# Top-2 expert choice on VectorE: max and max_index in place of the pairwise comparison

## The edit

The pairwise comparison of the eight softmax numerators (256 numbers in each partition, in six instructions) goes. Instead `max` sorts the eight logits of a token, and `max_index` finds the places of the sorted values, one call of each for each of the 4 row tiles; the first two places are compared with the expert numbers 0 to 7, and the two masks added. The division by the softmax sum is now a step of its own. The largest logit comes from `max` too, and ScalarE's exponential waits for the subtraction alone and not for the bank of logits to be free. GpSimd prepares the expert numbers where it prepared the mask of ties.

```diff
--- before.py
+++ after.py
@@ -143,7 +143,8 @@
         minus_half = sb("minus_half", [P, NT])
         minus_one = sb("minus_one", [P, NT])
         eps_row = sb("eps_row", [P, NT])
-        before = sb("before", [P, E, E])
+        expert_int = sb("expert_int", [P, E], mybir.dt.int32)
+        expert_no = sb("expert_no", [P, E])
         gains = sb("gains", [P, 4])
         gain_m = sb("gain_m", [P, 1])
         gain_f = sb("gain_f", [P, 1])
@@ -219,13 +220,15 @@
         assert 2 * TOK == NT * D and MC * D <= 3 * NT * D
         zm_h = sb("zm_h", [P, KH, TOK], F32R)
         zm_l = sb("zm_l", [P, KH, TOK], F32R)
-        lmax = sb("lmax", [P, NT])
         pexp = sb("pexp", [P, NT, E])
         psum_e = sb("psum_e", [P, NT])
         pinv = sb("pinv", [P, NT])
 
-        beats, ties = (flat(1, c)[:, 0:NT * E * E].rearrange("p (r e f) -> p r e f", r=NT, e=E) for c in (5, 6))
+        best = sb("best", [P, NT, E])
+        best_no = sb("best_no", [P, NT, E], mybir.dt.uint32)
+        picked = sb("picked", [P, NT, 2, E])
         ranks = sb("ranks", [P, NT, E])
+        shares = sb("shares", [P, NT, E])
         combine = sb("combine", [P, E, NT])
 
         combT_sb = flat(0, 6)[0:NT * E, 0:P]
@@ -265,6 +268,7 @@
             sem("q_done"), sem("p_done"), sem("ev_set"), sem("num_set"), sem("den_set"), sem("dinv_set"), sem("yw_set"))
         lmax_set, pexp_set, route_chain, combine_set, combT_out = (
             sem("lmax_set"), sem("pexp_set"), sem("route_chain"), sem("combine_set"), sem("combT_out"))
+        logits_seen = sem("logits_seen")
         rows_kept, sums_half, rows_half = sem("rows_kept"), sem("sums_half"), sem("rows_half")
         comb_in = [sem(f"comb_in{n}") for n in range(2)]
         up_full, tanh_done, gated_one, gated, weighted, hid_h_set, hid_l_set, down_done, sums_free = (
@@ -940,7 +944,7 @@
                 nc.scalar.activation(logitsT, bank[:, 0:P], ACT.Copy).then_inc(free_of("W", "route"), 1)
 
             def route(t):
-                wait_taken(act, t, "W", "logits")
+                act.wait_ge(lmax_set, t.count("W", 1, 1))
                 nc.scalar.activation(pexp[:], pexp[:], ACT.Exp).then_inc(pexp_set, 1)
 
             def squash(t, chunk):
@@ -1143,10 +1147,9 @@
             nc.gpsimd.memset(eps_row[:], EPS)
             nc.gpsimd.iota(pos_no[:], [[-1, S]], base=0, channel_multiplier=0).then_inc(pos_zero, 1)
             nc.gpsimd.memset(ident[:], 0.0).then_inc(ident_zero, 1)
-            nc.gpsimd.memset(before[:], 1.0).then_inc(ident_zero, 1)
+            nc.gpsimd.iota(expert_int[:], [[1, E]], base=0, channel_multiplier=0).then_inc(ident_zero, 1)
             pool.wait_ge(ident_zero, 2)
-            nc.gpsimd.affine_select(out=before[:], in_=before[:], compare_op=ALU.is_gt, fill=0.0, base=0,
-                                    pattern=[[1, E], [-1, E]], channel_multiplier=0).then_inc(consts_set, 1)
+            nc.gpsimd.tensor_copy(expert_no[:], expert_int[:]).then_inc(consts_set, 1)
             nc.gpsimd.affine_select(out=ident[:], in_=ident[:], compare_op=ALU.not_equal, fill=1.0, base=0,
                                     pattern=[[-1, P]], channel_multiplier=1).then_inc(consts_set, 1)
             pool.wait_ge(pos_zero, 1)
@@ -1482,25 +1485,27 @@
 
                     step[0] += 1
                     ins.then_inc(route_chain, 1)
-                    dve.wait_ge(route_chain, t.count("W", 7, step[0]))
-
-                chained(nc.vector.tensor_reduce(lmax[:], scores, AX.X, ALU.max))
-                nc.vector.tensor_tensor(pexp[:], scores, lmax[:].unsqueeze(2).broadcast_to([P, NT, E]), ALU.subtract).then_inc(free_of("W", "logits"), 1)
+                    dve.wait_ge(route_chain, t.count("W", 5, step[0]))
+
+                dve.sem_inc(logits_seen, 1)
+                for r in range(NT):
+                    last = nc.vector.max(best[:, r], scores[:, r])
+                chained(last)
+                nc.vector.tensor_tensor(pexp[:], scores, best[:, :, 0:1].broadcast_to([P, NT, E]), ALU.subtract).then_inc(lmax_set, 1)
+                for r in range(NT):
+                    last = nc.vector.max_index(best_no[:, r], best[:, r], scores[:, r])
+                last.then_inc(free_of("W", "logits"), 1)
+                wait_taken(dve, t, "W", "logits")
+                chained(nc.vector.tensor_tensor(picked[:], best_no[:, :, 0:2].unsqueeze(3).broadcast_to([P, NT, 2, E]),
+                                                expert_no[:].unsqueeze(1).unsqueeze(1).broadcast_to([P, NT, 2, E]), ALU.is_equal))
                 dve.wait_ge(pexp_set, t.count("W", 1, 1))
-                mine = pexp[:].unsqueeze(3).broadcast_to([P, NT, E, E])
-                other = pexp[:].unsqueeze(2).broadcast_to([P, NT, E, E])
-                nc.vector.tensor_reduce(psum_e[:], pexp[:], AX.X, ALU.add)
-                nc.vector.tensor_tensor(beats[:], other, mine, ALU.is_gt)
-                chained(nc.vector.tensor_tensor(ties[:], other, mine, ALU.is_equal))
-                chained(nc.vector.tensor_tensor(ties[:], ties[:], before[:].unsqueeze(1).broadcast_to([P, NT, E, E]), ALU.mult))
-                chained(nc.vector.tensor_tensor(beats[:], beats[:], ties[:], ALU.add))
-                nc.vector.reciprocal(pinv[:], psum_e[:])
-                chained(nc.vector.tensor_reduce(ranks[:], beats[:], AX.X, ALU.add))
-                chained(nc.vector.tensor_scalar(ranks[:], ranks[:], 1.5, None, ALU.is_lt))
-                chained(nc.vector.tensor_tensor(ranks[:], ranks[:], pexp[:], ALU.mult))
+                nc.vector.tensor_tensor(ranks[:], picked[:, :, 0], picked[:, :, 1], ALU.add)
+                chained(nc.vector.tensor_reduce(psum_e[:], pexp[:], AX.X, ALU.add))
+                chained(nc.vector.reciprocal(pinv[:], psum_e[:]))
+                chained(nc.vector.tensor_tensor(shares[:], pexp[:], pinv[:].unsqueeze(2).broadcast_to([P, NT, E]), ALU.mult))
                 if t.on["M"]:
                     wait_taken(dve, t, "M", "combT")
-                nc.vector.tensor_tensor(combine[:].rearrange("p e r -> p r e"), ranks[:], pinv[:].unsqueeze(2).broadcast_to([P, NT, E]), ALU.mult).then_inc(combine_set, 1)
+                nc.vector.tensor_tensor(combine[:].rearrange("p e r -> p r e"), ranks[:], shares[:], ALU.mult).then_inc(combine_set, 1)
 
             def turn(t):
                 first, t1 = t.fixed and t.i == 0, Turn(1, NB, True)
```

## The computation

```python
probs = jax.nn.softmax(xf @ router_w, axis=-1)            # 4096 x 8
topk_vals, topk_ids = jax.lax.top_k(probs, 2)             # ties go to the lower expert number
combine = jnp.zeros((N, E)).at[jnp.arange(N)[:, None], topk_ids].add(topk_vals)
gated = silu(einsum('nd,edf->enf', xf, w_gate))
up = einsum('nd,edf->enf', xf, w_up)
y = einsum('enf,efd->end', gated * up, w_down)
routed = einsum('ne,end->nd', combine, y)
out = x + tanh(g_ffn[1]) * (shared(xf) + routed)
```

## Baseline

| what | value |
|---|---|
| median of 3 runs | 749.77 us (749.05 to 750.68) |
| span of the profiled execution | 749.5 us, on the one core |
| mean granted clock of TensorE | 0.995 of full speed |
| TensorE busy (matmuls) | 711.2 us, 95% of the span |
| VectorE busy | 517.8 us, 69% |
| ScalarE busy | 362.2 us, 48% |
| GpSimd busy | 331.3 us, 44% |

### Its profile

The page is one execution under the profiler, slowest core; times in us unless marked ns, Lnnn a source line. Parts: engine busy times, 40 slices in busy tenths (PEclk is TensorE's granted clock), DMA queues, the critical chain, the costliest instruction groups (busy, mean ns, idle before and its releaser), DMA issues.

```text
span 749.5 us, 13056 instructions
## 1 busy us (share of the span) xinstructions
PE 711.2 (95%) x4612; PEld 591.8 (79%) x4612; DVE 517.8 (69%) x926; ACT 362.2 (48%) x693; POOL 331.3 (44%) x345
## 2 busy tenths in 40 slices
PE   7998988999999999999999999999999999898896
PEld 6786777788878888788877888787877888687786
DVE  3878396765877478774877478884777668798532
ACT  5664525653366435654365535554456444533221
POOL 2014104534538155443537155362646346276364
PEclk9999999999999999999999999999999999999999
DMA  8240000210112011110012011110012001021121
GB/s 295 73 128 0 1 29 1 67 34 29 58 42 58 15 43 57 57 42 15 27 57 84 14 42 56 54 44 14 28 56 71 27 30 40 1 71 43 58 58 55
DMA packets 31876, 37.04 MB, mean 49 GB/s; under 512 B 2959, under 2 KB 23141, under 8 KB 31845
## 3 DMA queue, kind: packets, MB, share of 16 engines
q1 hardware_dynamic: 31844, 36.63, 15.2%
HBM read 32.30 MB, written 4.33 MB: 49 GB/s over the span
## 4 chain that ended last, share of the span: by engine, by line
PE 63%; DVE 12%; issue 4%; POOL 4%; ACT 1%; DVEq 0%; POOLq 0%; ACTq 0%
PE sums L490 16%; PE gate_ps L490 15%; PE up_ps L490 13%; PE transit L490 7%; PE transit L567 3%; PE transit L482 2%; POOL act_sb L1183 2%; POOL hid_l L1174 2%; PE transit L577 2%; PE transit L597 2%; DVE act_sb L1426 1%; DVE bn_w L1366 1%; DVE act_sb L1424 1%; PE transit L621 1%; DVE wk L1459 1%
## 5 line engine op out<-in xcount | busy, mean ns | idle before, releaser
L1174 POOL TENSOR_TENSOR hid_l<-act_sb,hid_h 128x512 fp32r<-128x512 f32 x120 | 164.0, 1367 | 203.1 <-ACT hid_h L971 202.8
L1424 DVE SCALAR_TENSOR_TENSOR act_sb<-act_sb,gate_ps 128x512 f32<-128x512 f32 (+1 forms) x128 | 86.6, 676 | 112.0 <-ACT act_sb L953 112.0
L971 ACT ACTIVATE hid_h<-act_sb 128x512 fp32r<-128x512 f32 (+1 forms) x128 | 80.3, 627 | 115.9 <-POOL act_sb L1183 79.6
L1183 POOL TENSOR_TENSOR act_sb<-act_sb,late 128x512 f32<-128x512 f32 x64 | 97.7, 1526 | 61.3 <-DVE act_sb L1426 60.5
L490 PE MATMUL sums<-down_h,hid_h 128*128 128x256 f32 x320 | 91.9, 287 | 3.9 <-POOL hid_l L1174 3.9
L490 PE MATMUL sums<-down_h,hid_l 128*128 128x256 f32 x320 | 89.9, 281 | 0.0
L490 PE MATMUL sums<-down_l,hid_h 128*128 128x256 f32 x320 | 89.8, 281 | 0.0
L1426 DVE TENSOR_TENSOR act_sb<-act_sb,up_ps 128x512 f32<-128x512 f32 x120 | 82.4, 687 | 4.1
L953 ACT ACTIVATE act_sb<-gate_ps 128x512 f32<-128x512 f32 x80 | 47.2, 590 | 75.2 <-PE up_ps L490 66.1
L490 PEld LDWEIGHTS sums<-down_h,hid_h 128*128 128x128 f32 x320 | 60.3, 188 | 10.9 <-issue 8.0
L490 PE MATMUL gate_ps<-zm_h,gate_h 128*128 128x512 f32 x140 | 59.9, 428 | 9.2 <-DVE act_sb L1426 9.2
(11 more groups left out here) (204 smaller groups left out, 1639.3 us busy)
## 6 DMA issues: line engine op xcount, KB each, us to landing
late<-combine_rows SPq DMA_DIRECT2D x64, 256.0 KB, 3.1
ctx_tok<-in_ctx SPq DMA_DIRECT2D x8, 512.0 KB, 4.2
xa<-in_x SPq DMA_DIRECT2D x7, 512.0 KB, 3.5
out_x<-late SPq DMA_DIRECT2D x7, 512.0 KB, 3.0
wk<-in_L_ffn_w SPq DMA_DIRECT2D x2, 682.0 KB
late<-in_L_ffn_w_down SPq DMA_DIRECT2D x1, 1024.0 KB, 7.1
wk<-in_L_ffn_w_gate SPq DMA_DIRECT2D x2, 512.0 KB, 5.1
wk<-in_L_ffn_w_up SPq DMA_DIRECT2D x2, 512.0 KB, 5.0
```

The source lines that it names most:

```text
L971: nc.scalar.activation(hid_h[0:n, pos], act_sb[0:n, pos], ACT.Copy).then_inc(hid_h_set, 1)
L1174: nc.gpsimd.tensor_tensor(hid_l[:, pos], act_sb[:, pos], hid_h[:, pos].bitcast(F32), ALU.subtract).then_inc(hid_l_set, 1)
L1183: nc.gpsimd.tensor_tensor(act_sb[:, pos], act_sb[:, pos], comb_sb[:, pos], ALU.mult).then_inc(weighted, 1)
L1424: nc.vector.scalar_tensor_tensor(mine, mine, 1.0, gate_ps[pos][0:hidden_rows(chunk)], ALU.add, ALU.mult).then_inc(gated_one, 1)
```

## Expected

TensorE, busy 95% of the span, was taken as the bound, with VectorE's routing counting only where TensorE waits. Eight turns times 0.75 us made 6 us of gain, so 743.8 us, between 741.5 and 750.0.

## Measured

The edit saved 1.4% of the run time.

The kernel takes 740.38 us after the change (median of 4 runs, 739.49 to 740.72) against 749.66 us before it (median of 4 runs). The ratio is 0.986, with a 95% interval of 0.9839 to 0.9882, that is 8.8 to 12.1 us of gain; the medians alone differ by 9.28 us. The prediction was 743.8 us in a range of 741.5 to 750.0; the direction was right, and the gain larger than forecast, outside the range.

What follows compares the result with a forecast made beforehand.

Steps and rivals of the forecast that it cites:

- Where the change acts: TensorE's third group of up products waits for the first gating behind VectorE's routing, once in each of eight turns.
- The new routing's price: VectorE's routing, 3.78 us before, was to take 2.1 to 2.8 us, saving 1.0 to 1.7 us each.
- The rival that made each sort and search cost 0.45 us: VectorE's routing takes 4.9 us, 1.1 us longer, paid in full by eight turns: 758.6 us; slower given 0.10.
- The bound on the gain: TensorE's wait for the first gating: seven turns of 0.98 us and one of 0.67, at most 7.5 us.
- One turn for all: TensorE's wait of 0.98 us in a turn of the loop, taken for seven of the eight turns after a routing.
- The discount: 0.75 us survives per turn, since a wait removed on TensorE partly returns at the next hidden part or transposition.
- What saving beyond the wait is worth: Routing time saved on VectorE beyond the 0.98 us is lost, since TensorE then waits for nothing there.

## Looking back

### Why the prediction was right in its mechanism and too small in its size

**The main cause.** VectorE's routing of a block got 1.22 us shorter (3.68 to 2.46 us), and eight times in the kernel TensorE had been waiting for the gating that stands behind it in VectorE's order. The step in TensorE's stream that held this wait runs from the start of the transposition of `combine` to the start of the next product. It was 1.18 to 1.27 us in six turns and is 0.02 to 0.03 us; it fell from 2.18 to 0.93 us in the closing turn (the last but one, without stage A) and from 0.94 to 0.03 us in the last: 9.37 us together, against 9.28 us between the medians (749.66 and 740.38 us). With three useless products that made the new routing as long as the old, and all else of the change left in, the kernel took 1.0009 times the time before (0.999 to 1.0029).

**Where the change acts: right.** The prediction said that only the first gating after a routing matters, in eight turns. With shorter useless products that made the new routing 0.61 us longer, the step in a turn of the loop grew by 0.61 us, and with the old length restored it was back at 1.24 us, so VectorE's time there is paid one to one up to the old length.

**The new routing's price: right.** Forecast were 0.76 to 1.52 us for sorts and searches and about 1.3 us for the rest, so 1.0 to 1.7 us saved. Measured: 0.43 us from the first sort to the subtraction, 0.69 us from the first search to the comparison (381.54 to 382.23), 1.23 us from there to the next work, and 0.11 us for the subtraction between: 2.46 us, and 1.22 us saved. The rival that made each sort and search cost 0.45 us was far off: a sort takes 0.10 us in a row, a search with its load 0.15 us.

**The bound on the gain: wrong.** The prediction took the idle time that the timeline shows ahead of the waiting product, 0.98 us in one turn of the loop, for seven turns, and 0.67 us for the last: at most 7.5 us. That column starts at the modelled end of the transposition ahead, 0.27 us after its start, while without a wait the next product starts 0.02 us after that start. The wait was 1.24 us (a step of 1.26 us against 0.02 us), about 0.25 us more in each turn than the column shows. The Trainium skill says of this in "Perfetto Trace Analysis", section "Tensor Engine Instruction (MATMUL, LD_WEIGHTS)", that TensorE's end times are estimated and not observed; the trace agrees, with a transposition written down as 0.27 us long and the next product starting 0.02 us into it.

**One turn for all: wrong in the closing turn.** The prediction read one turn of the loop and put its 0.98 us into all but the last turn. In the closing turn the idle time was 1.90 us, as TensorE has no transpositions of the context between the first two chunks there; in the loop these eight take it 0.79 us (the next product starts at 391.45 us):

```profile
390.66 1.03 PE L482 MATMUL transit<-ident,ctx_tok 128*128 128x128 f32 x8
```

So this turn had room for the whole saving and still waits, 0.66 us by the idle column. Read in all eight turns, the column gives 0.91, 0.91, 0.96, 0.98, 1.00, 0.98, 1.90 and 0.67 us: 8.3 us in place of 7.5.

**The discount: wrong.** Of the 0.98 us per turn, 0.75 us was to survive, because a part would return at later waits (and 0.75 us was put for the last turn too, which by the prediction's own bound had 0.67). At the largest of these waits nothing returned: those on the low parts of the hidden values, which GpSimd makes, were 8.3 us and are 8.2 us, those on the tail part that VectorE makes 2.9 and 2.8 us, those on the normalised rows 3.4 and 3.4 us. From the first routing to the end the two profiles differ by 9.07 us, so that of the 9.37 us no more than 0.3 us returned on balance. The discount took 1.5 us off the 7.5 us with no row to rest on, and the bound itself was 1.9 us below the 9.4 us that were gained: 6.0 + 1.5 + 1.9 = 9.4 us.

**What saving beyond the wait is worth: right.** The prediction said that what goes beyond TensorE's wait is lost. With the searches left out, the routing was a further 0.68 us shorter and the ratio 0.9852 against 0.986 with them, no difference within the intervals; only the closing turn's step fell, by 0.68 us. That 1.22 us were saved where 1.24 us were waited in a turn of the loop is chance: the change took nearly all that was there.

**What the rest of the diff did: nothing to speak of.** The earlier exponential is worth 0.05 us per routing (2.46 us, and 2.51 us when it waits as before), since even then it ends only that much too late for VectorE. The other constants of GpSimd are in the kernel with the three useless products too, which gained nothing.

### What to carry to other kernels

Read a wait of TensorE from start to start, against the same pair of instructions where nothing waits, and not from the idle column: behind a short matmul the column hid a fifth of the wait. Read it in every turn, not in one, the closing and the last above all. Take a discount off such a gain only for a named later wait; and before shortening an engine's step further, see whether the other engine still waits for it, as here 0.68 us more were worth nothing in seven turns of eight.

### What the runs showed of the hardware

On 128 partitions, a sort of eight values from PSUM took 156 ns, and four in a row started 0.10 us apart. A search is two instructions in the trace, a load of the eight values of 74 ns and the search of 166 ns. That agrees with the Trainium skill, "Vector Engine (DVE) Microarchitecture Reference", section 3.9, which describes the index search as a separate pass made of such a load and a find. Twelve narrow instructions on eight values together, 1.1 us, were cheaper than the four elementwise steps on 256 values that went, which started 0.34 to 0.46 us apart and took 1.7 us.

TensorE's clock differed from one execution to the next, also at places that the change does not touch. Between 70 and 110 us, ahead of the first routing, it was granted 0.91 and 0.92 in the profiled execution of the kernel before, and 1.00 throughout after the change and with the searches left out. In the two kernels with useless products in the routing, and in the one whose exponential waits as before, it was 0.91 from 680 to 700 us. This is why the spans of two profiles must be compared stretch by stretch.
